# Small attention: exponentials over three banks instead of two

### What does this kernel compute?

```python
scale = e ** (-0.25)                      # e = 128, h = 16 heads of s = 8
k = (x @ Wk).reshape(b, t, h, s).transpose(0, 2, 1, 3)
q = (x @ Wq).reshape(b, t, h, s).transpose(0, 2, 1, 3)
v = (x @ Wk).reshape(b, t, h, s).transpose(0, 2, 1, 3)
dot = jnp.einsum('bhqd,bhkd->bhqk', q * scale, k * scale)
attn = jax.nn.softmax(dot, axis=-1)
out = jnp.einsum('bhqk,bhkd->bhqd', attn, v)
out = out.transpose(0, 2, 1, 3).reshape(b, t, e)
return out @ Wo + bo
```

### What was edited?

One exponential takes three banks (1536 columns), and the six score banks are two sets of three. The 64 banks of a block's scores are numbered as units, in order of key tile and head, and taken three at a time: 21 exponentials of three banks and a last one of a single bank. The probabilities are held in four buffers of three banks in place of six of two. TensorE waits for one exponential at a time, writes the scores of the exponential two ahead, and then does the weighted sums of the key tile whose last unit was in that exponential, if there is one. The extras stay behind the same key tiles.

```diff
-    JT = 2 * NT
+    UNITS = G * NT
+    WIDE = 3
+    JT = -(-UNITS // WIDE)
     TOTAL = NI * JT
-    RING, PROBS = 3, 6
+    RING, PROBS = 2, 4
...
-        probs = sb("probs", [P, PROBS, 2, CH])
+        probs = sb("probs", [P, PROBS, WIDE, CH])
...
+        def units_of(j):
+            return range(WIDE * j, min(WIDE * (j + 1), UNITS))
+
+        def tiles_ended_by(j):
+            return [u // G for u in units_of(j) if u % G == G - 1]
...
                 if n >= PROBS:
-                    act.wait_ge(pv_done, (n - PROBS) // 2 + 1)
-                bank = 2 * (n % RING)
-                nc.scalar.activation(probs[:, n % PROBS, :, :], ps[:, bank:bank + 2, :], ACT.Exp, scale=SCALE)\
+                    it, j = (n - PROBS) // JT, (n - PROBS) % JT
+                    act.wait_ge(pv_done, it * NT + units_of(j)[-1] // G + 1)
+                bank, wide = WIDE * (n % RING), len(units_of(n % JT))
+                nc.scalar.activation(probs[:, n % PROBS, 0:wide, :], ps[:, bank:bank + wide, :], ACT.Exp, scale=SCALE)\
                     .then_inc(exp_done, 1)
...
-                for hh in range(2):
-                    bank = 2 * (n % RING) + hh
-                    ins = score(ps[:, bank, :], it, 2 * pair + hh, kt, not guarded)
+                for u in units_of(j):
+                    bank = WIDE * (n % RING) + u % WIDE
+                    ins = score(ps[:, bank, :], it, u % G, u // G, not guarded)
...
                 for h in range(G):
-                    n = it * JT + 2 * kt + h // 2
+                    j, part = (kt * G + h) // WIDE, (kt * G + h) % WIDE
                     last = nc.tensor.matmul(ps[W * h:W * (h + 1), ACC, :], v_strip[:, kt, it // NCH * G + h, :],
-                                            probs[:, n % PROBS, h % 2, :], start=(kt == 0), stop=(kt == NT - 1))
+                                            probs[:, (it * JT + j) % PROBS, part, :], start=(kt == 0), stop=(kt == NT - 1))
...
-                for kt in range(NT):
-                    m = it * NT + kt
-
-                    pe.wait_ge(exp_done, 2 * m + 2)
-                    for n in (2 * m + 3, 2 * m + 4):
-                        if n < (TOTAL if not guarded else (it + 1) * JT):
-                            scores(n)
-                    weigh(it, kt)
-                    if not guarded and it > 0 and kt == 1:
-                        sums(it - 1)
-                    if not guarded and it > 0 and kt == 5:
-                        project(it - 1)
-                    if not guarded and kt in (8, 12):
-                        for n in next_tiles(it)[kt // 12:kt // 12 + 1]:
-                            row_tile(n, it)
+                for j in range(JT):
+                    n = it * JT + j
+                    pe.wait_ge(exp_done, n + 1)
+                    if n + RING < (TOTAL if not guarded else (it + 1) * JT):
+                        scores(n + RING)
+                    for kt in tiles_ended_by(j):
+                        weigh(it, kt)
+                        if not guarded and it > 0 and kt == 1:
+                            sums(it - 1)
+                        if not guarded and it > 0 and kt == 5:
+                            project(it - 1)
+                        if not guarded and kt in (8, 12):
+                            for tile in next_tiles(it)[kt // 12:kt // 12 + 1]:
+                                row_tile(tile, it)
```

More of the change, by code:

```diff
@@ L1037, in scores @@
                 it, j = n // JT, n % JT
-                kt, pair = j // 2, j % 2
                 if j == 0:
                     pe.wait_ge(rows_ready, rows_for(it))
-                for hh in range(2):
-                    bank = 2 * (n % RING) + hh
-                    ins = score(ps[:, bank, :], it, 2 * pair + hh, kt, not guarded)
+                for u in units_of(j):
+                    bank = WIDE * (n % RING) + u % WIDE
+                    ins = score(ps[:, bank, :], it, u % G, u // G, not guarded)
                     if guarded:
-                        ins = nc.tensor.matmul(ps[:, bank, :], k.ones[:], shift[:, 2 * pair + hh, :, :],
+                        ins = nc.tensor.matmul(ps[:, bank, :], k.ones[:], shift[:, u % G, :, :],
                                                start=False, stop=True)
```

### What does the profiler show before the change?

The page is one execution under the profiler, slowest core; times in us unless marked ns, Lnnn a source line. Parts: engine busy times, 40 slices in busy tenths (PEclk is TensorE's granted clock), DMA queues, the critical chain, the costliest instruction groups (busy, mean ns, idle before and its releaser), DMA issues. The chain is left out here.

```text
span 2159.9 us, 28782 instructions
## 1 busy us (share of the span) xinstructions
PE 1973.2 (91%) x10070; PEld 971.0 (45%) x10070; DVE 1313.0 (61%) x1844; ACT 1264.5 (59%) x1530; POOL 108.5 (5%) x171
## 2 busy tenths in 40 slices
PE   2987999899884889799999999999999999999979
PEld 1862222222221776444444445454545454545436
DVE  5481222222214577577777777777777786868676
ACT  1328999999994213555555565555555555555532
POOL 2010000000001000100000000000000000000000
PEclk7999999999997999799999999999999999999989
DMA  4000000000000001000000000000000000000000
GB/s 130 1 2 1 1 1 1 1 1 1 1 1 1 1 10 32 1 1 0 0 1 0 0 0 0 0 0 0 0 0 0 0 0 0 0 0 0 0 1 20
DMA packets 21007, 11.51 MB, mean 5 GB/s; under 512 B 10928, under 2 KB 18736, under 8 KB 20912
## 3 DMA queue, kind: packets, MB, share of 16 engines
q1 hardware_dynamic: 20912, 10.32, 2.0%
HBM read 9.27 MB, written 1.05 MB: 5 GB/s over the span
## 5 line engine op out<-in xcount | busy, mean ns | idle before, releaser
L1414 ACT ACTIVATE s_a_probs<-banks 128x1024 f32<-128x1024 f32 x512 | 506.9, 1023 | 314.6 <-PE banks L1528 312.2
L1528 PE MATMUL banks<-s_a_q_rows,s_a_k_rows 128*128 128x512 f32 x2056 | 555.7, 412 | 4.1 <-issue 3.3
L1547 PE MATMUL banks<-s_a_probs,s_a_values 128*64 128x512 f32 x2048 | 510.0, 608 | 0.0
L948 ACT ACTIVATE s_a_probs<-banks 128x1024 f32<-128x1024 f32 x512 | 475.3, 1072 | 19.6 <-PE banks L1033 19.6
L1528 PEld LDWEIGHTS banks<-s_a_q_rows,s_a_k_rows 128*128 128x128 f32 x2056 | 370.1, 189 | 245.0 <-issue 96.7
L1481 DVE TENSOR_TENSOR s_a_part_sum<-s_a_probs,s_a_part_sum 128x1024 f32<-128x1024 f32 x384 | 466.6, 1249 | 12.8 <-ACT s_a_probs L1414 8.6
L1054 PE MATMUL banks<-s_a_probs,s_a_v_strip 128*32 128x512 f32 x2048 | 273.7, 606 | 0.3 <-ACT s_a_probs L948 0.3
L1547 PEld LDWEIGHTS banks<-s_a_probs,s_a_values 128*64 128x64 f32 x2048 | 118.4, 135 | 229.9 <-issue 219.2
L1460 DVE RECIPROCAL s_a_inverse<-banks 128x512 f32<-128x512 f32 x32 | 107.4, 3358 | 152.9 <-PE banks L1556 152.9
L1033 PE MATMUL banks<-s_a_q_rows,s_a_k_rows 32*128 32x512 f32 x1024 | 131.0, 499 | 59.6 <-ACT s_a_probs L948 48.5
L1033 PEld LDWEIGHTS banks<-s_a_q_rows,s_a_k_rows 32*128 32x128 f32 x1024 | 49.4, 183 | 274.3 <-ACT s_a_probs L948 267.3
(11 more groups left out here) (361 smaller groups left out, 1763.4 us busy)
## 6 DMA issues: line engine op xcount, KB each, us to landing
t_w_all<-in_L_ffn_w_dram SPq DMA_DIRECT2D x1, 2048.0 KB, 8.6
x_tokens<-in_L_attn_x_dram SPq DMA_DIRECT2D x4, 256.0 KB, 4.1
t_w_all<-in_L_ffn_w_dram SPq DMA_DIRECT2D x2, 512.0 KB, 5.8
out_dram<-x_tokens SPq DMA_DIRECT2D x4, 256.0 KB, 2.3
t_b_all<-in_L_ffn_b_dram SPq DMA_DIRECT2D x1, 512.0 KB, 7.9
a_w_all<-in_L_attn_Wq_dram SPq DMA_DIRECT2D x1, 512.0 KB, 4.5
a_w_all<-in_L_attn_Wk_dram SPq DMA_DIRECT2D x1, 512.0 KB, 6.8
a_w_all<-in_L_attn_Wv_dram SPq DMA_DIRECT2D x1, 512.0 KB, 8.1
```

What stands on the lines that cost most here:

```text
L948: nc.scalar.activation(probs[:, n % PROBS, :, :], ps[:, bank:bank + 2, :], ACT.Exp, scale=SCALE)\
L1414: nc.scalar.activation(probs[:, j % PROBS, :, :], ps[:, 2 * (j % RING):2 * (j % RING) + 2, :], ACT.Exp, scale=SCALE).then_inc(exp_done, 1)
L1528: ins = nc.tensor.matmul(out, k_rows[:, par, s, kt * P:(kt + 1) * P], q_at(odd)(s, order), start=(order == 0), stop=(order == 1 and last))
L1547: last = nc.tensor.matmul(ps[D * s:D * (s + 1), ACC, :], values[:, par, j, D * s:D * (s + 1)], probs[:, j % PROBS, s, :], start=(j == 0), ...
```

### What were the times without the change?

| What | Value |
|---|---|
| time, median of 3 runs | 2162.16 us (2160.65 to 2162.34) |
| profiled execution, its own time | 2161.71 us |
| its span in the profile | 2159.9 us |
| TensorE busy | 1973.2 us, 91% of the span |
| ScalarE busy | 1264.5 us, 59% |
| VectorE busy | 1313.0 us, 61% |
| exponentials of the small attention (L948), first start | 170.9 us |
| the same, last start | 663.9 us |
| ScalarE busy from 315 to 415 us | 95.64 us of 100 |
| TensorE busy from 315 to 415 us | 90.08 us of 100, granted clock 1.00 |

### Faster or slower?

Slower: a run takes 0.74% more time than it did.

| | before | after |
|---|---|---|
| median (lowest to highest), us | 2161.4 (2160.16 to 2162.34), 4 runs | 2176.86 (2174.78 to 2180.73), 4 runs |
| ratio after / before | | 1.0074 (95% interval 1.0056 to 1.0091) |
| profiled execution, its own time, us | 2161.71 | 2180.73 |
| its span, us | 2159.9 | 2178.9 |

The forecast had the direction right and the size too small: 2167 us was forecast, and the time lies outside the range of 2155 to 2176 us.

A forecast was written before the change was run, and what follows sets the result against it. ScalarE was taken to bound the small attention, with TensorE close behind. 2162 us less 11 of exponentials plus 18 of stalls (23 to 41) gave 2169, taken as 2167 because three scores may take TensorE less; range 2155 to 2176 us.

The forecast's parts named there:

- ScalarE sets the pace, and a wider exponential saves only the part that doesn't scale: Small attention's exponentials: one 1536-column start every 1.34 us, a block 28.6 us for 29.3, 11 us saved over 16 blocks.
- Each extra holds ScalarE up by about 0.69 us, for 0.43 before: Turns with a sum, projection or row tile: 0.54 us lost plus 0.15 from neighbouring turns, 54 times, 37 us for 23.
- The short last exponential of a block costs 0.25 us: End of each block: the 512-column exponential hides too little of the scores behind it, about 0.25 x 16 = 4 us.
- No term for TensorE's clock: Small attention stage: the prediction counted only exponentials and stalls, and gave no size for a change of TensorE's clock.
- The strongest way to a faster kernel: Small attention: three scores 0.1 us below four, exponentials every 1.32 us, stalls near 30 us, about 2154 us; chance of faster 0.24.

### Why the prediction had the direction right and the size too small

The main cause of the slowdown is lost slack. A turn is one pass of TensorE's loop in the changed kernel: the scores of one exponential, in most turns the weighted sum of a key tile, and in up to four turns of a block an extra (the sums, the projection or a row tile) behind it. After the change TensorE may be late by less before ScalarE stands still, and a turn in which it does scores, a weighted sum and an extra (2.48 us) overruns that by more. In a regular block at full clock the exponentials shrank from 29.34 to 28.74 us, and the stalls grew from 1.76 to 3.38, so the block went from 31.10 to 32.12 us. The test of it: with the four extras of a block moved to the turns that hold no weighted sum, and nothing else altered, the block fell to 30.81 us and the kernel to 2158.5 us, from 2178.8 for the change as it was made on the same chip; about 3 of these 20 us are falls of TensorE's clock that the profile with the moved extras doesn't have. The new loop is not the cause: run with two banks an exponential and three sets it took 2161.6 us for 2161.9 before.

Step by step:

- **ScalarE sets the pace, and a wider exponential saves only the part that doesn't scale.** Right. One every 1.34 us was forecast and 1.342 measured. The short one of 512 columns at the end of a block was put at 0.49 us; it added 0.56 in the blocks with row tiles and 0.49 in the last four, so the saving was about 10 us and not 11.
- **Each extra holds ScalarE up by about 0.69 us, for 0.43 before.** Right in kind, a little high: the four breaks behind the extras are 0.60, 0.72, 0.59 and 0.51 us, 0.61 in the mean. Three scores hold TensorE 0.43 us, as long as four; even the single score of a block's last turn holds it 0.43 us (428.40 to 428.83). The forecast time of 2167 us was set 2 below its own sum of 2169 for a gain there that did not come. The Trainium skill (TensorEngine Tiling (Array Packing), Key Properties) says that a change of the tiling mode drains TensorE. By that a change from 32-row scores to 128-row weighted sums would cost the same however many scores stand before it; the 0.43 us for one, two, three or four agree, though no run shows the drain itself.
- **The short last exponential of a block costs 0.25 us.** This step failed by size: it cost 0.48 us in blocks without row tiles and 0.96 us in those with them. The second row tile makes TensorE late, the turns that follow take it 1.43 us for ScalarE's 1.34, so it does not catch up, and then comes the exponential that hides only 0.56 us. The forecast added this term as if each stall ended before the next cause began. Measured it is 0.96 x 12 + 0.48 x 3, about 13 us for the 4 forecast; of these 9 the high price of the extras (0.69 for 0.61 us, 54 times) gave back 4. With the 2 us above and the 1 us less saved, the blocks at full clock account for about 8 us more than the forecast had.
- **No term for TensorE's clock.** Missing: the forecast had the stage at the clock of before, without a reason given. The first block starts at 1.2 GHz; TensorE's turn of scores and weighted sum is 2.59 us long there, and the clock rose at 182 us after for 176 before, so that block is 3.3 us longer. Inside the stage it fell again three times in one profile (4.7 us) and twice in another (3.2 us); the profile before the change shows none there (granted clock 1.00 from 180 to 650 us).

The sum of what was measured, in the profiled execution: 3.3 us for the first block, 4.7 for the falls and 11.6 for the regular blocks make 19.6, beside 19.0 between the spans. The medians are 15.5 us apart, as the profiled execution was the slowest of four; how many falls the others had is not known. The strongest way to a faster kernel, that three scores take TensorE 0.1 us less than four and its turns no longer fall behind ScalarE, did not happen.

Open is what makes the clock fall. Ahead of the three falls of the first profile TensorE had been busy for 1.16 us of 2, 0.94 of 2 and 2.85 of 4, in the light turns at the seam of two blocks. But a block whose clock stayed up has the same light turns (1.16 us of 2). Two matmuls put into that gap left a profile without falls and 2176.0 us, but another order of the same work had the gap and no falls as well.

### What carries over to other kernels?

Making an instruction of the pacing engine wider saves its fixed part, here 0.06 us in 0.92, and in a fixed number of banks it costs buffer sets; compare the saving with what the coarser exchange adds to every place where the other engine is late already. Write the other engine's turn beside the pacing engine's (here 1.43 us for 1.34, and 2.48 with an extra): where it is longer, delays add up until a turn with less work comes, and a short turn of the pacing engine right behind them makes the stall larger. Where the widths don't divide evenly, some turns are light; the small jobs belong there. Moved there, they made the kernel 20 us faster here (some 3 of them the clock), 2158.5 us for 2161.9 before the change.

### What was not expected of the hardware?

- A group of score matmuls of 32 rows and 512 columns ahead of a 128-row matmul holds TensorE for 0.41 to 0.43 us whether it has one, two, three or four; two groups back to back take 0.62 to 0.66 us, so the second adds only about 0.2.
- TensorE's granted clock fell to 0.50 in the middle of a stage in which it is busy for over 90% of the time, for about 3 us each time, in only two or three of sixteen blocks, though those of one kind are otherwise alike to 0.02 us (32.10 to 32.12); each fall cost 1.6 us or so.
